# Part of the states of a selective scan gets B delta u from TensorE by diagonal matrices, and VectorE weights one state per direction in its PSUM bank

**Profiler page.** One profiled execution on the slowest core, in us unless ns is written; L12 is line 12 of the kernel. 1 busy time (PEld: TensorE's weight loads), 2 busy tenths in 40 slices (PEclk: granted clock), 3 DMA queues, 4 the chain that ended last, 5 costly groups with the idle time before them and its releaser, 6 DMA issues.

```text
span 189.4 us, 3013 instructions
## 1 busy us (share of the span) xinstructions
PE 169.7 (90%) x912; PEld 97.5 (51%) x912; DVE 148.7 (78%) x250; ACT 134.7 (71%) x309; POOL 97.2 (51%) x100
## 2 busy tenths in 40 slices
PE   7999999987779967798598899989999999999993
PEld 2344747665569555566476767664333333243332
DVE  6493999999999999999999775847677806888403
ACT  2537999999999999999999824646836606666200
POOL 6434469999999999999999600000000405000000
PEclk9999999999978999999999999999999999999999
DMA  4793197777868887798887899000000551000000
GB/s 140 163 217 78 29 314 241 236 242 234 295 195 293 249 299 245 242 279 278 290 285 225 191 210 177 7 0 2 3 0 6 140 141 38 14 3 0 0 0 28
DMA packets 23741, 28.54 MB, mean 151 GB/s; under 512 B 8185, under 2 KB 12766, under 8 KB 23726
## 3 DMA queue, kind: packets, MB, share of 16 engines
q1 hardware_dynamic: 23406, 28.19, 51.1%
q10 hardware_dynamic: 320, 0.16, 0.3%
HBM read 27.91 MB, written 0.44 MB: 150 GB/s over the span
## 4 chain that ended last, share of the span: by engine, by line
PE 40%; ACT 9%; DVE 7%; issue 4%; POOL 1%; DVEq 0%
PE ps L1270 20%; PE ps L1290 10%; ACT scaled L554 5%; ACT rings L573 3%; DVE rings L766 3%; PE ps L1047 2%; PE ps L956 1%; DVE ps L753 1%; POOL rings L476 1%; PE ps L1058 1%; PE ps L1326 1%; PE ps L1239 1%; PE ps L1216 1%; PE ps L1208 1%; DVE t L863 1%
## 5 line engine op out<-in xcount | busy, mean ns | idle before, releaser
L476 POOL TENSOR_TENSOR rings<-rings,cr 128x512 f32<-128x512 f32 x63 | 77.9, 1267 | 4.7 <-DMA cr<-c_rows 4.2
L766 DVE TENSOR_TENSOR_SCAN rings<-rings,ps 128x512 f32<-128x512 f32 x63 | 72.5, 1200 | 0.1
L573 ACT ACTIVATE rings<-delta,a_neg 128x510 f32<-128x510 f32 x64 | 51.2, 884 | 0.0
L1032 PE MATMUL ps<-ident,rings 128*128 128x128 f32 x236 | 37.7, 284 | 8.2 <-POOL rings L476 7.1
L554 ACT ACTIVATE scaled<-ps,b_tok 128x128 f32<-128x128 f32 x132 | 43.8, 574 | 0.0
L653 ACT ACTIVATE si<-ps 128x512 f32<-128x512 f32 (+1 forms) x44 | 26.3, 597 | 23.0 <-PE ps L1270 23.0
L1270 PE MATMUL ps<-fd,wup 64*128 64x512 f32 (+1 forms) x136 | 40.3, 600 | 0.7 <-DVE fd L871 0.5
L1032 PEld LDWEIGHTS ps<-ident,rings 128*128 128x128 f32 x236 | 26.8, 144 | 19.0 <-POOL rings L476 9.1
L929 DVE TENSOR_TENSOR rings<-ps,si 128x512 f32<-128x512 f32 (+1 forms) x31 | 21.2, 690 | 13.5 <-ACT si L653 13.2
L498 POOL TENSOR_TENSOR fdg<-fd,gb 64x512 f32<-64x512 f32 x4 | 5.0, 1272 | 47.8 <-DMA gb<-g_rows 47.8
L1270 PEld LDWEIGHTS ps<-fd,wup 64*128 64x128 f32 (+1 forms) x136 | 15.7, 182 | 22.9 <-DVE rings L929 12.2
(11 more groups left out here) (223 smaller groups left out, 187.8 us busy)
## 6 DMA issues: line engine op xcount, KB each, us to landing
cr<-bc_rows SPq DMA_DIRECT2D x48, 256.0 KB, 4.2
cr<-c_rows SPq DMA_DIRECT2D x16, 256.0 KB, 3.9
br<-bc_rows SPq DMA_DIRECT2D x15, 256.0 KB, 4.7
wup<-w_up_dram SPq DMA_DIRECT2D x8, 341.0 KB, 5.1
wdn<-w_down_dram SPq DMA_DIRECT2D x4, 160.0 KB
wdn<-w_down_dram SPq DMA_DIRECT2D x4, 128.0 KB
gb<-g_rows SPq DMA_DIRECT2D x4, 128.0 KB, 4.5
delta<-g_rows SPq DMA_DIRECT2D x4, 128.0 KB, 3.8
```

What stands on the lines that cost most here:

```text
L476: nc.gpsimd.tensor_tensor(hc[:, q], hs[:, q], cr[:, row_slot(n)], ALU.mult).then_inc(weighted, 1)
L573: nc.scalar.activation(da[:, n % AHEAD, :, 1:L], delta[:, k, :].rearrange("p (b l) -> p b l", b=B)[:, :, 1:L], ACT.Exp, scale=a_neg[:, k * ...
L766: nc.vector.tensor_tensor_scan(driven(q) if n == K * N - 1 else hs[:, q, :], da[:, n % AHEAD].rearrange("p b l -> p (b l)"), driven(q), 0. ...
L1032: last = nc.tensor.matmul(by_token[:, ::-1] if n // N % 2 else by_token, hc[:, q % BODY, t * P:(t + 1) * P], ident[:], start=False, stop=n ...
```

**Starting point.**

| what | us |
|---|---|
| median of 3 runs | 191.59 |
| the profiled execution's own time | 191.24 |
| its span in the profile | 189.4 |
| TensorE busy | 169.7 (90%) |
| VectorE busy | 148.7 (78%) |
| ScalarE busy | 134.7 (71%) |
| GpSimd busy | 97.2 (51%) |
| C rows of directions 1 to 3, 256 KB each, issue to landing | 4.2 |
| B rows, 256 KB each, issue to landing | 4.7 |

**Computes.**

```python
L, n = 256, 16                                # tokens of one image, states
xz = x @ in_proj_w;  xi, z = split(xz)        # x: 2 images of 16x16 tokens, group-normed
u = silu(conv3x3(xi) + conv_b)                # 128 channels, 2 x 256 tokens
x_dbl = u projected                           # per direction: dt (16 rows), B (16 rows), C (16 rows)
for each of 4 directions (rows, rows back, columns, columns back):
    delta = softplus(dt @ dt_w + dt_b);  A = -exp(A_logs)
    h = exp(delta * A[:, n]) * h + (delta * u) * B[n]     # over the tokens, for 16 states n
    y += sum over n of h[n] * C[n]  +  D * u
x = x + (y * silu(z)) @ out_proj_w
t = x + windowed attention (7 tokens, 1 head)
t = t + 8 experts, the best 2 gated (64 -> 682 -> 64, silu(h1) * h3)
```

**Change tried.** The list of states is split anew. In directions 1 to 3 three states each (`DIAG`), and three in direction 0, get B delta u whole from TensorE: four products of delta u by tokens (`du_toks`) with a 128x128 diagonal of B (`dg`). The diagonal is made in DRAM: an image of zeros is stored once, a DMA writes the 512 values of the B row on its diagonals, and a second DMA loads the 256 KB. Three states per direction (`FED`) get their B row spread by TensorE straight from the projection weights and `u`, and VectorE multiplies it by delta u; the loaded B rows and the copy of delta u in a bank are gone. `SCALED` has 34 states, and VectorE's products for B delta u are 18, not 27. ScalarE copies delta u by tokens to SBUF in each direction. One state per direction from 1 on (`OWN`) is scanned into its own bank, and VectorE, not GpSimd, weights it with C.

```diff
-TURN_AT = [2, N - 2, N + 12, 2 * N + 12]
-SPREAD_AT = [N - 1, 2 * N - 1, 3 * N - 1]
+TURN_AT = [7, N - 2, N + 12, 2 * N + 12]
 STORE_AT = [8, N + 2]
-FED = [N + j for j in (0, 1, 5, 9, 13)] + [2 * N + j for j in (0, 3, 6, 10, 13)] + [3 * N + j for j in (0, 3, 6, 9, 12)]
-SCALED = [11, 12, 14, 15] + [n for n in range(N, K * N) if n not in FED]
-B_ROWS = 4
-B_LEAD = 3
+FED = [k * N + j for k in range(1, K) for j in (0, 8, 12)]
+DIAG = [9, 10, 13] + [k * N + j for k in range(1, K) for j in (3, 6, 11)]
+SCALED = [11, 12, 14, 15] + [n for n in range(N, K * N) if n not in FED and n not in DIAG]
+OWN = [k * N + 4 for k in range(1, K)]
+KEEP_TOK_AT = [8, N + 1, 2 * N + 1, 3 * N + 1]
+DIAG_SLOTS = 3
+IMAGE_LEAD = 8
+DIAG_LEAD = 4
...
-        du_tok = sb("du_tok", [P, NT, D])
         scaled = sb("scaled", [P, SCALED_SLOTS, NT, D])
+        du_toks = sb("du_toks", [P, 2, NT, D])
+        dg = sb("dg", [P, DIAG_SLOTS, NT, P])
+        images = nc.dram_tensor("images", (DIAG_SLOTS, P, NT * P), FP32, kind="Internal").ap()
         cb = sb("cb", [4 * N, T])
         cr = sb("cr", [D, ROWS, T])
-        br = sb("br", [D, B_ROWS, T])
-        c_rows = nc.dram_tensor("c_rows", (N, T), FP32, kind="Internal").ap()
+        c_rows = nc.dram_tensor("c_rows", (2 * N, T), FP32, kind="Internal").ap()
         bc_rows = nc.dram_tensor("bc_rows", (K // 2, 4 * N, T), FP32, kind="Internal").ap()
...
-        def turned_through(n):
-
-            return n + 1 - sum(m <= n for m in FED)
-
         def used_through(n):
 
-            return n + 1 - sum(m <= n for m in SCALED)
-
-        def b_slot(n):
-            return FED.index(n) % B_ROWS
+            return n + 1 - sum(m <= n for m in SCALED + DIAG)
+
+        def own_through(n):
+
+            return sum(m <= n for m in OWN)
+
+        def pooled_through(n):
+
+            return n + 1 - own_through(n)
+
+        def wait_weighted(eng, n):
+
+            if n in OWN:
+                eng.wait_ge(own_weighted, own_through(n))
+            else:
+                eng.wait_ge(weighted, pooled_through(n))
...
-        BANKS_TURN = (2, 4, 2, 5)
-        BANKS_DU = (None, 5, 4, 2)
+        BANKS_TURN = (5, 4, 2, 5)
...
+            sp.wait_ge(zeros_set, 1)
+            for i in range(DIAG_SLOTS):
+                sp.dma_start(images[i], zeros).then_inc(images_zero, 16)
+
+            def load_image(n):
+                i = DIAG.index(n)
+                if i >= DIAG_SLOTS:
+                    sp.wait_ge(diag_in[i % DIAG_SLOTS], 16 * (i // DIAG_SLOTS))
+                at = images[i % DIAG_SLOTS]
+                diagonal = bass.AP(tensor=at.tensor, offset=at.offset, ap=[[NT * P + 1, P], [P, NT], [1, 1]])
+                sp.dma_start(diagonal, row_of(n, 0).rearrange("o (t p) -> p t o", t=NT),
+                             allow_slow_non_contiguous=True).then_inc(image_in[i % DIAG_SLOTS], 16)
+
+            def load_diag(n):
+                i = DIAG.index(n)
+                if i >= DIAG_SLOTS:
+                    sp.wait_ge(b_ready, DIAG[i - DIAG_SLOTS] + 1)
+                sp.wait_ge(image_in[i % DIAG_SLOTS], 16 * (i // DIAG_SLOTS + 1))
+                sp.dma_start(dg[:, i % DIAG_SLOTS].rearrange("p t c -> p (t c)"),
+                             images[i % DIAG_SLOTS]).then_inc(diag_in[i % DIAG_SLOTS], 16)
...
             def row_of(n, c):
                 k, j = n // N, n % N
                 if k == 0:
-                    return c_rows[j:j + 1]
+                    return c_rows[c * N + j:c * N + j + 1]
                 at = (2 * c + k % 2) * N + j
                 return bc_rows[k // 2, at:at + 1]
 
-            def load_b(n):
-                i = FED.index(n)
-                if i >= B_ROWS:
-                    sp.wait_ge(b_used, used_through(FED[i - B_ROWS]))
-                sp.dma_start(br[:, i % B_ROWS], row_of(n, 0).broadcast_to([P, T])).then_inc(b_row_in[i % B_ROWS], 16)
-
             sp.wait_ge(rows_kept, 1)
-            sp.dma_start(c_rows, cb[N:2 * N]).then_inc(rows_out, 16)
+            sp.dma_start(c_rows, cb[0:2 * N]).then_inc(rows_out, 16)
             sp.wait_ge(rows_out, 16)
             for n in range(K * N):
                 if n in STORE_AT:
                     store_rows(STORE_AT.index(n))
                 if n >= ROWS:
-                    sp.wait_ge(weighted, n - ROWS + 1)
+                    wait_weighted(sp, n - ROWS)
                 sp.dma_start(cr[:, row_slot(n)], row_of(n, 1).broadcast_to([P, T])).then_inc(row_in[row_slot(n)], 16)
-                if n + B_LEAD in (N, 2 * N):
-                    sp.wait_ge(rows_out, 16 * ((n + B_LEAD) // N + 1))
-                if n + B_LEAD in FED:
-                    load_b(n + B_LEAD)
+                if n + IMAGE_LEAD in DIAG:
+                    if n + IMAGE_LEAD == DIAG[0]:
+                        sp.wait_ge(images_zero, 16 * DIAG_SLOTS)
+                    for half in (1, 2):
+                        if n + IMAGE_LEAD == N * half + 3:
+                            sp.wait_ge(rows_out, 16 * (half + 1))
+                    load_image(n + IMAGE_LEAD)
+                if n + DIAG_LEAD in DIAG:
+                    load_diag(n + DIAG_LEAD)
+                if n + 1 in (N, 2 * N):
+                    sp.wait_ge(rows_out, 16 * ((n + 1) // N + 1))
...
+            nc.gpsimd.memset(zeros, 0.0).then_inc(zeros_set, 1)
...
-                    if n == K * N - 1:
-                        break
-                    wait(pool, scanned, n + 1)
-                    pool.wait_ge(row_in[row_slot(n)], row_loads(n))
-                    wait(pool, summed, n - BODY + 1)
-                    nc.gpsimd.tensor_tensor(hc[:, q], hs[:, q], cr[:, row_slot(n)], ALU.mult).then_inc(weighted, 1)
+                    if n not in OWN and n < K * N - 1:
+                        wait(pool, scanned, n + 1)
+                        pool.wait_ge(row_in[row_slot(n)], row_loads(n))
+                        wait(pool, summed, n - BODY + 1)
+                        nc.gpsimd.tensor_tensor(hc[:, q], hs[:, q], cr[:, row_slot(n)], ALU.mult).then_inc(weighted, 1)
...
-                if k:
-                    act.wait_ge(dut_ready, k + 1)
-                else:
-                    act.wait_ge(dut_kept, 1)
+                act.wait_ge(dut_ready, k + 1)
                 if j >= SCALED_SLOTS:
-                    act.wait_ge(b_ready, turned_through(SCALED[j - SCALED_SLOTS]))
+                    act.wait_ge(b_ready, SCALED[j - SCALED_SLOTS] + 1)
                 for t in range(NT):
-                    by_token = ps[:, BANKS_TURN[k], t * P:(t + 1) * P] if k else du_tok[:, t, :]
+                    by_token = ps[:, BANKS_TURN[k], t * P:(t + 1) * P]
                     last = nc.scalar.activation(scaled[:, j % SCALED_SLOTS, t, :], by_token, ACT.Copy,
                                                 scale=b_tok[:, t, k // 2, k % 2 * N + n % N:k % 2 * N + n % N + 1])
...
-                    elif n == 4:
-                        act.wait_ge(dut_ready, 1)
-                        nc.scalar.activation(du_tok[:].rearrange("p t d -> p (t d)"), ps[:, BANKS_TURN[0], :],
+                    elif n in KEEP_TOK_AT:
+                        j = KEEP_TOK_AT.index(n)
+                        act.wait_ge(dut_ready, j + 1)
+                        if j >= 2:
+                            act.wait_ge(b_ready, (j - 1) * N)
+                        nc.scalar.activation(du_toks[:, j % 2].rearrange("p t d -> p (t d)"), ps[:, BANKS_TURN[j], :],
                                              ACT.Copy).then_inc(dut_kept, 1)
...
             def times_b(n):
                 k, q = n // N, n % BODY
-                if n in SCALED:
+                if n in SCALED or n in DIAG:
                     return
-                if n % N == 0:
-                    if k:
-                        dve.wait_ge(du_spread, k)
-                    else:
-                        dve.wait_ge(du_ready, 1)
-                if n in FED:
-                    dve.wait_ge(b_row_in[b_slot(n)], 16 * (FED.index(n) // B_ROWS + 1))
-                    dve.wait_ge(scanned, n - BODY + 1)
-                    nc.vector.tensor_tensor(driven(q), br[:, b_slot(n)], ps[:, BANKS_DU[k], :], ALU.mult).then_inc(b_used, 1)
-                else:
-                    dve.wait_ge(b_ready, n + 1)
-                    nc.vector.tensor_tensor(driven(q), driven(q), du[:, 0, :], ALU.mult).then_inc(b_used, 1)
+                dve.wait_ge(du_ready, k + 1)
+                dve.wait_ge(b_ready, n + 1)
+                nc.vector.tensor_tensor(driven(q), driven(q), du[:, k % 2, :], ALU.mult).then_inc(b_used, 1)
 
             def scan(n):
                 q = n % BODY
                 dve.wait_ge(da_ready, n + 1)
-                if n in SCALED:
-                    dve.wait_ge(b_ready, turned_through(n))
+                if n in SCALED or n in DIAG:
+                    dve.wait_ge(b_ready, n + 1)
                 else:
                     dve.wait_ge(b_used, used_through(n))
-                wait(dve, weighted, n - BODY + 1)
```

(82 more changed lines are left out.)

**Estimate beforehand.** With VectorE, ScalarE and GpSimd all full, relief counts only as far as all three get it, and ScalarE was taken to set the end in directions 1 to 3: 191.59 - 1.1 - 0.2 = 190.3 us, between 186.5 and 195.5.

**After the run.** Slower: a run takes 0.87% more time than it did.

The changed kernel takes 192.19 us (median of 20 runs, 190.32 to 196.01), beside 190.87 us of the kernel before (20 runs): a ratio of 1.0087, 95% interval 1.0066 to 1.0108. Some executions of either kernel take about 2% longer than the rest, and every ratio here is of the others alone (the two medians would give 1.0069). The profiled execution took 195.46 us (span 193.6), longer than most; its first scan starts 2.9 us later than in the profile before, and that start varies from execution to execution, so the stages are compared from the first scan on.

What follows compares the result with a forecast made beforehand.

Steps and rivals of the forecast that it cites:

- the new transfers: DMA queue: three 256 KB loads go, twelve writes of 512 single values come, sharing it with C rows; no term in the sum.
- TensorE gets longer products but has 4.8 us free in 24: Last 24 us of the states: TensorE is busy 19.18 us, so its longer products got no term in the sum.
- The rival that was named, the DMA: Each of twelve image writes holds GpSimd up 0.5 us; about 196 us. Slower by over 2% had chance 0.18.
- ScalarE as the limit: Directions 1 to 3: ScalarE, with no idle time ahead of its scaled pieces, sets the end.
- its relief: ScalarE loses three scaled states, 3.0 us, and gains three copies of delta u, 1.9 us, leaving only 1.1 us.
- VectorE's own work: VectorE loses nine products for B delta u, gains three weightings: six fewer at 0.67 us, 4.0 us less.
- four scaled pieces: ScalarE: 0.99 us from the first piece's start to the next exponential's start; three scaled states lost save 3.0 us.
- a copy of delta u by tokens: ScalarE: 512 columns like an exponential, 0.62 us to the next start; three added copies take 1.9 us.
- not 0.2: Direction 0, where VectorE loses three products and ScalarE works ahead: may give some tenths more, 0.2 us in the sum.

**Why the forecast of a small gain was wrong.**

- **The main cause, and the first step that failed: the new transfers stood at nothing in the sum.** The forecast was 190.3 us, 0.7% faster; measured was 192.19 us, 0.9% slower (1.0087), inside the range of 186.5 to 195.5 but on the other side. The gain existed and was taken back twice, by two things that the sum put at nothing. With the diagonals of direction 0 neither written nor loaded, and all else the same, the kernel took 189.4 us (ratio 0.9955, beside 1.0084 of the changed kernel on the same chip): these transfers cost 2.5 us and turn the gain into a loss. With TensorE's new products shortened as well, it took 188.2 us (0.9889).
- **The second step that failed: TensorE gets longer products but has 4.8 us free in 24, so they stood at nothing too.** A free share over a stretch is not a free slot when one is needed. TensorE's work is in order, and a bank is free again only four states later. A B row that it spreads over the partitions straight from the projection weights (L1122) takes 0.86 us, where VectorE's product before took a row that the DMA had brought; VectorE waits for that five times, 2.6 us in all:

```profile
DVE ps L782 <- PE ps L1122: 2.6, 5, 1.2
```

  With the products by a diagonal cut to turns of 0.44 us and the spread rows to 0.22 us, and all transfers kept, the kernel took 190.49 us (ratio 1.0001), 1.6 us less. The last direction went from 21.0 to 20.05 us. How much of it belongs to either kind of product was not run apart. The Trainium skill, "TensorE: Matmul & The Clock Gate", section Terms, calls TensorE's transpose mode 4 times faster for float32. Here it is 2 times: four turns take 0.44 us to the next start, four products by a diagonal 0.89.
- **The rival that was named, the DMA, came true, but by another way than was priced.** The forecast named it as the way to a loss and priced it as 0.5 us at each of the twelve writes of a B row into an image, 6 us in all. The nine of directions 1 to 3 cost nothing measurable: from state 15 to 47 the scans took 40.9 us with them, and 40.9 us with all twelve left out, and the last direction 21.0 us either way. The three in direction 0 cost 1.9 us in the profile in which TensorE kept its full clock (25.47 to 23.58 us to state 15), since they go out among the first C rows, when GpSimd has no rows in stock. In a second profile of the same kernel they cost 3.6 us: TensorE was busy for 0.65 us of two behind the late row, and then its granted clock was at 0.54 and 0.61 of full speed over 4 us, an estimated 1.7 us of its work (0.46 and 0.39 of two microseconds each). (The 2.5 us of the whole kernel comes from two ratios that are each known to about 0.6 us.) A row came 1.5 us late, TensorE waited behind it, and ScalarE then 2.3 us for B by tokens:

```profile
39.05 0.28 ACT L575 ACTIVATE b_tok<-ps 128x128 f32<-128x128 f32 x1 [2.27 <-PE ps L1101]
```

- **Why such a write is dear.** It moves 2 KB as 512 single values. With them the DMA engines, over 4 us of the second profile, had shares of 1.00 and 0.95 and moved 133 and 182 GB/s, without them 338 and 280 at shares of 0.94 and 0.95. Written as one row of 2 KB at the same place in the queue it cost next to nothing (190.70 us, ratio 1.0015). The Trainium skill, "DMA: Bandwidth & Descriptors", section Rules for kernel authors, says that a non-contiguous last dimension becomes one descriptor per element. The trace agrees: with the twelve writes left out there are 6,336 fewer packets under 512 B (8,185 against 14,521), and 12 x 512 = 6,144 are the single values.
- **ScalarE as the limit: borne out, but its relief was mis-sized, 1.3 us where 2.1 came.** With both obstacles gone (the transfers of direction 0 and the long products) the scans took 83.50 us from the first start to the last, 2.1 us less than before, and every wait of VectorE that the profile shows there (0.6 us) was for ScalarE. VectorE's own work shrank by 3.5 us (six products at 0.59 us from start to start, not at their mean of 0.67), of which 1.4 us did not arrive. An exponential (0.61 us) and four scaled pieces (1.00 us) cost what the forecast took, 0.62 and 0.99. But a copy of delta u by tokens was priced like an exponential and takes 0.48 us, so that the three cost 1.4 us and not 1.9:

```profile
49.28 0.64 ACT L621 ACTIVATE du_toks<-ps 128x512 f32<-128x512 f32 x1
49.76 0.77 ACT L605 ACTIVATE rings<-delta,a_neg 128x510 f32<-128x510 f32 x1
```

  And the forecast left out that ScalarE reads delta u for the four scaled states of direction 0 from the PSUM bank now, and no longer from a copy in SBUF. Four pieces took 1.17 us to the next start before (the first two rows) and take 1.00 us now (the others), 0.7 us less in all:

```profile
36.49 1.27 ACT L554 ACTIVATE scaled<-du_tok,b_tok 128x128 f32<-128x128 f32 x4
37.66 0.71 ACT L573 ACTIVATE rings<-delta,a_neg 128x510 f32<-128x510 f32 x1
41.44 1.16 ACT L586 ACTIVATE scaled<-ps,b_tok 128x128 f32<-128x128 f32 x4
42.44 0.77 ACT L605 ACTIVATE rings<-delta,a_neg 128x510 f32<-128x510 f32 x1
```

  With these two, ScalarE's relief is 2.97 - 1.44 + 0.68 = 2.2 us, near the 2.1 us that came. It came in another place than forecast: direction 0 gave 1.6 us (23.85 to 22.23), not 0.2, and the three others 0.5 us, not 1.1.

**What to carry to other kernels.**

When an engine that goes in order is given longer work, look for the spot where it has the least lead, not for its mean idle time. Near the start of a pipeline, before the loads have a lead, keep transfers of single values away from them: here three writes of 2 KB, each in 512 pieces, cost 1.9 us together, while the same writes in one piece cost next to nothing, and three loads of 256 KB nothing measurable.

**What the runs showed of the hardware that was not expected.**

The start varied from execution to execution. TensorE's clock fell once and once not after the same pause: it was busy for 0.68 and for 0.65 of two microseconds in the two profiles of the changed kernel, stayed at 2.4 GHz in the first and fell to a mean of 0.54 and 0.61 of it over the next 4 us in the second. At the start, in the profile after, TensorE's weight loads of the convolution came 0.85 us apart, in that before 0.43, though the page shows the granted clock at full speed (2.4 GHz) in this stretch of both, and each row names only the engine's own issue as what it waited for:

```profile
11.72 0.34 PEld L1033 LDWEIGHTS ps<-x_col,w_fold 128*128 128x128 f32 x1 [0.52 <-issue]
12.57 0.34 PEld L1033 LDWEIGHTS ps<-x_col,w_fold 128*128 128x128 f32 x1 [0.52 <-issue]
13.42 0.34 PEld L1033 LDWEIGHTS ps<-x_col,w_fold 128*128 128x128 f32 x1 [0.52 <-issue]
```

That alone moved the first scan from 20.1 to 22.9 us. The spacing of 0.85 us also stands in two later profiles of kernels with the same start (first scans at 21.6 and 21.8 us). In four others, which store the same images of zeros at the start, it is 0.43 us and the first scan came at 18.7 to 20.1 us, so the stores alone do not bring it. What does stays open. Also open is how single values hold the DMA engines up: in the first profile after, their share was only 0.63 and 0.69 from 28 to 32 us, at 149 and 151 GB/s, so that the engines are full of them is shown in one of the two profiles; that half of the bytes move is shown in both.
